# Low-frequency attention: products with v and the inverse transform as pairs in halves of the array

## What was changed

v is held once: 256 columns for each group instead of 512, in its projection and in its tile. A unit's product with v becomes two products that stand in the two column halves of the array, each with the same 64 columns of v and with the two heads that belong to that half of the partitions; VectorE copies the result with one instruction instead of two. The inverse transform of two units becomes four pairs of half-height products: rows 0 to 63 of the array write one PSUM bank, rows 64 to 127 the other. The pairs are issued in every second step, for both banks at once, and wait until both banks were added. TensorE's wait for the constants moves from before the projections to behind them. The scores are as before.

```diff
-        v = sb("v", [P, G, NKV * 2 * HD])
+        v = sb("v", [P, G, NKV * HD])
...
-                    pairs = [(v[:, at, :], src[:, :], 1.0)]
+                    pairs = [(v[:, at, :], src[:, 0:NKV * HD], 1.0)]
...
-                        need(act, inverted, (g - 1) * NKV)
+                        need(act, inverted, (g - 1) * 2)
...
-                            for e in range(2):
-                                dve.tensor_copy(oT[HD * e:HD * (e + 1), 2 * u[1]:2 * u[1] + 2, :],
-                                                o_ps[HD * e:HD * (e + 1), :].rearrange("p (m e c) -> p m e c", e=2, c=P)[:, :, e, :]
-                                                ).then_inc(o_ready, 1)
-                        if at is None or 0 <= at - 2 < G:
-                            n = (g - 2) * NKV + j
-                            dve.wait_ge(inverted, n + 1)
-                            rows = xres[:, bass.ds(n * 2, 2), :]
+                            dve.tensor_copy(oT[:, 2 * u[1]:2 * u[1] + 2, :],
+                                            o_ps[:, 0:2 * P].rearrange("p (m c) -> p m c", c=P)).then_inc(o_ready, 1)
+                        if 0 <= at - 2 < G:
+                            n = (g - 2) * 2 * NKV + NKV * (j % 2) + j // 2 * 2
+                            dve.wait_ge(inverted, (g - 2) * 2 + j // 2 + 1)
+                            rows = xres[:, n:n + 2, :]
...
                 pe.wait_ge(loaded, LOADS)
-                pe.wait_ge(const_ready, 3)
...
-                            pe_l, pe_r = x_rows(k, at), v_wT[:, k, :, :, :].rearrange("p j e d -> p (j e d)")
+                            pe_l, pe_r = x_rows(k, at), v_wT[:, k, :, 0, :]
...
                 pe.wait_ge(dve_took, taken_count(1, len(UNITS)))
+                pe.wait_ge(const_ready, 3)
...
-                            need(pe, o_ready, n * 2)
-                            pe.matmul(o_ps[:, :], v[:, bass.ds(u[0], 1), u[1] * 2 * HD:(u[1] + 1) * 2 * HD]
-                                      .rearrange("p a d -> p (a d)"),
-                                      probsT[:, u[1] % 2, :, :].rearrange("p h c -> p (h c)"), start=True,
-                                      stop=True).then_inc(weighed, 1)
-                        if at is None or 0 <= at - 2 < G:
-
-                            n = (g - 2) * NKV + j
+                            need(pe, o_ready, n)
+                            for e in range(2):
+                                ins = pe.matmul(o_ps[HD * e:HD * (e + 1), 0:2 * P], v[:, u[0], u[1] * HD:(u[1] + 1) * HD],
+                                                probsT[:, u[1] % 2, e::2, :], start=True, stop=True, tile_position=(0, HD * e))
+                            ins.then_inc(weighed, 1)
+                        if 0 <= at - 2 < G and j % 2 == 0:
+
+                            n = (g - 2) * 2 + j // 2
                             pe.wait_ge(low_ready, g - 1)
-                            need(pe, added, n - 1)
+                            need(pe, added, n * 2)
                             for t in range(2):
-                                ins = pe.matmul(out_ps[j % 2][:, t * D:(t + 1) * D], idft[:, 2 * j + t, :], low[:, :],
-                                                start=True, stop=True)
+                                for b in range(2):
+                                    rows = slice(P // 2 * b, P // 2 * (b + 1))
+                                    ins = pe.matmul(out_ps[b][:, t * D:(t + 1) * D], idft[rows, NKV * b + j + t, :], low[rows, :],
+                                                    start=True, stop=True)
                             ins.then_inc(inverted, 1)
...
-                        pe.wait_ge(o_ready, g * (2 * NKV))
+                        pe.wait_ge(o_ready, g * NKV)
```

More of the change, by code:

```diff
@@ L794, in _ @@
                             pe_r = C.xlow[:, k, at * G:(at + 1) * G, :, :].rearrange("p b r f -> p (b r f)")
-                        ins = pe.matmul(ps[n % 8][:, :], pe_l, pe_r, start=(k == 0), stop=(k == KD - 1))
+                        out = ps[n % 8][:, 0:NKV * HD].rearrange("p (j d) -> p j d", d=HD) if what == "v" else ps[n % 8][:, :]
+                        ins = pe.matmul(out, pe_l, pe_r, start=(k == 0), stop=(k == KD - 1))
                     ins.then_inc(proj_done, 1)
```

## The program it belongs to

```python
q = (xf @ qw.T).reshape(B, T, NH, HD).transpose(0, 2, 1, 3)
kk = (xf @ kw.T).reshape(B, T, NKV, HD).transpose(0, 2, 1, 3)
v = (xf @ vw.T).reshape(B, T, NKV, HD).transpose(0, 2, 1, 3)
...
scores = jnp.einsum('bhqd,bhkd->bhqk', q, kk) / np.float32(np.sqrt(HD))
scores = jnp.where(mask[None, None], scores, jnp.finfo(scores.dtype).min)
p = jax.nn.softmax(scores, axis=-1)
o = jnp.einsum('bhqk,bhkd->bhqd', p, v)
...
return (o @ ow.T).reshape(B, nc, k, D)
...
A_low_fused = alpha * A_low + (1.0 - alpha) * X_low
Y_hat = jnp.concatenate([A_low_fused, A_high], axis=2)
Y = jnp.fft.irfft(Y_hat, n=C, axis=2)
```

## Baseline

| | |
|---|---|
| median of three runs | 2305.41 us |
| profiled execution | 2304.56 us, its span 2302.4 us |
| granted TensorE clock, mean | 0.963 |
| busy PE | 2099.9 us (91%) |
| busy DVE | 1816.0 us (79%) |
| busy ACT | 1288.3 us (56%) |
| busy POOL | 782.4 us (34%) |

### Profiler output for the unedited kernel

The page is one execution under the profiler, slowest core; times in us unless marked ns, Lnnn a source line. Parts: engine busy times, 40 slices in busy tenths (PEclk is TensorE's granted clock), DMA queues, the critical chain, the costliest instruction groups (busy, mean ns, idle before and its releaser), DMA issues. The chain is left out here.

```text
span 2302.4 us, 49522 instructions
## 1 busy us (share of the span) xinstructions
PE 2099.9 (91%) x15990; PEld 985.9 (43%) x15990; DVE 1816.0 (79%) x5659; ACT 1288.3 (56%) x2656; POOL 782.4 (34%) x830
## 2 busy tenths in 40 slices
PE   5599899949999997999999999999999967999998
PEld 4588547724444442333333333333333323444443
DVE  6599435568899886888888888888888828888886
ACT  6655245423333332888877887888888742333332
POOL 3434212213333343333333333333333112434333
PEclk8799999979999997999999999999999987999999
DMA  7000000040000001111111111111111110000000
GB/s 227 0 1 0 1 1 1 1 146 1 1 1 1 1 1 37 47 46 44 49 49 49 44 49 49 47 47 45 45 47 44 42 40 10 18 27 18 27 18 28
DMA packets 87298, 77.70 MB, mean 34 GB/s; under 512 B 32574, under 2 KB 77470, under 8 KB 86446
## 3 DMA queue, kind: packets, MB, share of 16 engines
q1 hardware_dynamic: 87094, 75.13, 11.1%
HBM read 49.34 MB, written 25.73 MB: 33 GB/s over the span
## 5 line engine op out<-in xcount | busy, mean ns | idle before, releaser
L1599 DVE CUSTOM_DVE_ANT_0 b_biased<-b_s_ps,b_bias_tab 128x512 bf16<-128x512 f32 x1024 | 665.3, 687 | 120.7 <-PE b_s_ps L1706 112.7
L1547 ACT ACTIVATE b_probsT<-b_t_ps,b_s_unscale 128x512 f32<-128x512 f32 x1024 | 646.7, 684 | 184.4 <-PE b_t_ps L1726 181.1
L2012 ACT ACTIVATE part_f<-experts__f,gscaled_f 128x256 f32<-128x256 f32 x512 | 214.2, 469 | 420.4 <-PE experts__f L2273 420.3
L2273 PE MATMUL experts__f<-w_hi_f,xT_hi_f 128*128 128x512 f16 x1024 | 391.1, 382 | 5.1 <-DVE acc_f L2129 5.0
L2273 PE MATMUL experts__f<-w_lo_f,xT_hi_f 128*128 128x512 f16 x1024 | 389.6, 380 | 0.0
L2273 PE MATMUL experts__f<-w_hi_f,xT_lo_f 128*128 128x512 f16 x1024 | 389.4, 380 | 0.0
L1967 POOL TENSOR_TENSOR pair_f<-part_f 128x512 f32<-128x512 f32 x128 | 167.1, 1306 | 435.3 <-ACT part_f L2012 435.3
L1745 PE MATMUL b_o_ps<-b_probsT,b_v_sb 128*32 128x512 f32 x2048 | 272.7, 604 | 0.8 <-ACT b_probsT L1547 0.4
L2129 DVE SCALAR_TENSOR_TENSOR acc_f<-experts__f,gscaled_f,acc_f 128x256 f32<-128x256 f32 x384 | 185.8, 484 | 66.0 <-PE experts__f L2273 50.1
L1706 PE MATMUL b_s_ps<-b_stacks 48*128 48x512 f16 x1024 | 203.0, 393 | 22.1 <-DVE b_q_max L1599 13.4
L1719 PE MATMUL b_t_ps<-b_stacks 52*128 52x512 f16 x1024 | 196.0, 380 | 5.4 <-ACT b_probsT L1547 3.7
(11 more groups left out here) (282 smaller groups left out, 3630.5 us busy)
## 6 DMA issues: line engine op xcount, KB each, us to landing
b_stacks<-b_q_parts SPq DMA_DIRECT2D x384, 32.0 KB, 1.8
b_stacks<-b_k_parts SPq DMA_DIRECT2D x384, 32.0 KB, 1.8
xres<-in_x_dram SPq DMA_DIRECT2D x16, 512.0 KB, 4.5
b_q_parts<-b_parts SPq DMA_DIRECT2D x32, 256.0 KB, 2.0
b_k_parts<-b_parts SPq DMA_DIRECT2D x32, 256.0 KB, 2.0
out_dram<-xres SPq DMA_DIRECT2D x16, 512.0 KB, 2.9
b_bias_tab<-b_ext SPq DMA_DIRECT2D x1, 4352.0 KB, 12.6
b_stacks<-in_few_dram SPq DMA_DIRECT2D x1, 2048.0 KB
```

Of the source, the lines that this page charges most:

```text
L1547: act.activation(probsT[:, kt, 2 * hp + e, :], bank(t_ps, e, t)[:, :], ACT.Exp, scale=s_unscale[:, 0:1]).then_inc(exp_done, 1)
L1599: dve.tensor_tensor_reduce(out=biased[:, t % 2, e, :], in0=bank(s_ps, e, t)[:, :], in1=bias_tab[:, window * S:(window + 1) * S], scale=1.0 ...
L2012: act.activation(part[:, j % 2, e - 4, :], main[n][:, h * D:(h + 1) * D], ACT.Copy, scale=gscaled[:, par, j, e:e + 1]).then_inc(scalar_fre ...
L2273: ins = pe.matmul(main[n][:, :], xs[:, par, j, k, :], ws[:, k, n * 512:(n + 1) * 512], start=(m == 0), stop=(m == 3 * KD - 1))
```

## Expected

The prediction took TensorE to bound the low-frequency attention nearly everywhere. Its terms, 9.5 + 6.9 + 18 = 34 us off 2305.4, gave about 2271 us; predicted 2272 us, range 2263 to 2289.

## Timing with the edit

New time over old: 0.9878, so faster.

The changed kernel takes 2277.4 us (median of 4 runs, 2275.64 to 2278.35) where the kernel before took 2305.24 us (4 runs): 27.8 us less, a ratio of 0.9878 with a 95% interval of 0.9861 to 0.9895. The prediction was 2272 us.

What follows compares the result with a forecast made beforehand.

Steps and rivals of the forecast that it cites:

- the 10 us set aside for new waiting: Attention groups: with TensorE's steps shorter, about 1.2 us of new waiting in each of 8 groups, 10 us.
- The late start: Stage start: projections no longer held 9.1 us by GpSimd's negated identity, first four passes no longer slow; 9.5 us saved.
- The projection of v: Projection of v: 32 passes of 512 columns in 13.9 us; at 256 columns 6.9 us go.
- The pairs: Products with v and inverse, about 27.8 us each, should halve as pairs; 18 us of 27.8 left after new waiting.
- the eight quarter passes: Another stage's eight float32 column passes over quarters in about 1 us, cited as evidence that pairs should halve.
- The strongest way to the other side: Groups: TensorE stalls on VectorE's adds, halves do not overlap; 4 us lost per group, about 2310 us; slower 0.02.

## Looking back

### Why the prediction was right about the gain and wrong about the groups

**The outcome and its cause.** The kernel became 27.8 us faster (2305.24 to 2277.4 us), 1.2%, near the predicted 2272 us and inside the range of 2263 to 2289. The attention stage gave 28.7 us in the trace: 9.9 up to the projection of v, 7.2 in it, 11.7 in the groups; the rest of the kernel, which is unchanged, differs by up to 2.3 us between executions. So three causes made the gain, as forecast: an earlier start, a projection of half the width, and overlapping half products. The first two terms held. In the third the reason given for the loss was wrong, and that the total came so near is in part luck: the 10 us set aside for new waiting, which did not come, stood in for most of the roughly 14 us that changes of form cost and that the prediction put at nothing.

**The late start, predicted 9.5 us, was right.** With the wait for the constants moved alone, the kernel took 2297.34 us against 2305.74 us, and the time from the stage's start to the first v pass fell from 51.18 to 41.31 us, as in the changed kernel. It holds a part that is not waiting: the first 4 us of passes after the 9.1 us of idling ran at a mean granted clock of 0.54, and now at 1.00. The prediction's own terms, 9.1 us of idling and some 2 us of slow passes, add up to 11.2 and not to 9.5; but 1.05 us of idling is left in the changed kernel. Measured, the first pass starts 8.1 us earlier, and the other 1.8 us are the slow passes.

**The projection of v, predicted 6.9 us, was right** (7.15 us from its first pass to the first scores): its busy time fell from 13.9 to 7.1 us with half the columns in each whole-array pass.

**The pairs, predicted 27.8 us of halved passes less 10 us of new waiting, gave 11.7 us, and waiting was not where the rest went.** The step that failed is the halving, with the price of entering and leaving halves put at nothing: pairs do overlap, but changing between the whole array and halves, or between column and row halves, costs about 0.18 us each time (a change of form), and the changed kernel does it 10 times in a group. The run that shows it changed the form alone: whole products turned into pairs over the same 512 columns, with nothing else moved, made the kernel 5.6 us slower and a group 0.70 us longer, with 1.38 us a group above its passes and its waits, and 0.68 us less waiting. The direct test of the forecast cause thinned the softmax of both kernels to 32 of 128 columns, so that TensorE hardly waited: the period of a group fell from 16.97 to 16.19 us before and from 15.36 to 14.66 us after, and the saving of the change was 1.53 us a group then, and 1.61 with the whole softmax. Halving the passes would be 3.45 us; 1.80 went into changes of form, in either case, and what waits took was small: 0.04 us more than before with the whole softmax, 0.12 with the thin one. At 0.18 us and 10 changes the 8 groups lose some 14 us, an estimate from these groups, which is most of the 16 us between 27.8 and 11.7; where the rest went stays open.

**How it looks in the trace.** Behind a change of form the first weight load starts together with the first pass (378.64 and 378.64 us for the inverse), where it ran 0.42 us ahead while all was whole (417.24 and 417.66). Part of the price stands in the neighbours: whole turns ahead of a product went from 0.44 to 0.54 us, whole scores behind the inverse from 0.86 to 0.97. The Trainium skill, "TensorEngine Tiling (Array Packing)", section "Key Properties", says that changing the tiling mode drains TensorE. The trace fits this, and the price here is 0.17 to 0.18 us a change in four edited kernels and the changed one; how much of it is the drain and how much the weight load that comes late, no run separates. The prediction had rows of pairs that overlapped in another stage and took from them the rate inside a block of pairs, not what it costs to enter and leave one. That price could be read there in the kernel before: the eight quarter passes read as "about 1 us" start at 1301.75 us, and the next block, again of another form, starts 1.00 us later, where two overlapped passes of 512 columns are 0.86:

```profile
1302.75 0.39 PE L1706 MATMUL b_s_ps<-b_stacks 48*128 48x512 f16 x2
```

**Waiting for the softmax engines did exist,** but in both kernels: 0.85 us a group before, 0.89 after. It moves about. With the products as pairs and the inverse whole, a group waits only 0.06 us and its period is 15.85 us: of the 1.12 us saved against before, 0.79 is waiting that the slower steps took in. Pairing the inverse as well halves 1.73 us of passes but brings only 0.49, since 0.83 us of waiting comes back and two more changes cost 0.40. With the products of two units put together (thin softmax), the time for changes fell by 0.69 us a group and waits for the softmax rose by 0.77, and the time stayed. So no run shows what a group would take if changes of form were free, and the last of these runs suggests that waiting would take in a part of the 1.80 us. Over all groups the product pairs are worth 8.1 us, the inverse pairs 3.6.

**The strongest way to the other side,** stalls because both inverse banks must be emptied before the next pair, showed only in the last group, once, for 1.48 us, and the halves did overlap: two products over the same 512 columns took 1.01 us as a pair, where two in a row would take 1.7.

### What to carry to other kernels

Price work in halves of the array by block, not by pass: take the halved passes and add about 0.18 us (this kernel's float32 passes, at a granted clock of 1.00) for each entry, exit or change of halves; a float32 product of 0.86 us became 0.58, with another 0.2 in its neighbours. Long or adjacent blocks of one form pay the change less often, but moving work together also empties other steps, where the next engine's chain then shows. And look for waits that stand ahead of work which does not need them: the cheapest line of this change, one wait moved, gave about a third of its gain.

### What the runs showed of the hardware that was not expected

- A change of form costs the same for short and long blocks: a block of products over 256 columns took 0.15 us over its passes, one over 512 columns 0.15 us, two units' products together 0.15 us.
- Entering row halves from column halves is no cheaper than going back to the whole array: the inverse pairs behind the product pairs took 1.06 us for passes of 0.87. A block of products alone, with the turn ahead and the scores behind it, costs 0.36 us for two changes; with a block of the inverse behind the products it is 0.55 us for three.
